# The last layer's full 3x3 convolution, computed by minimal filtering over pairs of rows

## The diff under test

The full convolution works on pairs of output rows. For each pair four "points" are formed from four input rows (d0-d2, d1+d2, d2-d1, d1-d3) and four combinations of the three weight rows (w0, (w0+w1+w2)/2, (w0-w1+w2)/2, w2); each point is convolved over the three horizontal taps only, and the two output rows are m0+m1+m2 and m1-m2-m3. VectorE makes the row combinations (transform, eight units of 4 operations), the two inner weight combinations (weight_points) and, with one copy by ScalarE, the output rows. The two halves of the image (r = 0 and 1) go to the two column halves of the array, in two parts. The result is written into Z at once, and the first differences D are made from Z.

The diff, without the new semaphores and the allocations of mid and wg:

```diff
--- before.py
+++ after.py
@@ -2423,7 +2423,10 @@
     PW = W + 2
     HALF = TILES // 2
     PH = H // 2 + 2
-    FULL_ORDER = (0, 2, 1, 3)
+    POINTS3 = 4
+    UR = 8
+    UNITS = [(part, c, r) for part in range(2) for c in range(CC) for r in range(2)]
+    U_ORDER = (0, 2, 1, 3, 4, 5, 6, 7)
     TILE_ORDER = (0, 1, 4, 5, 2, 3, 6, 7)
     ROUND_ORDER = (4, 0, 5, 1, 6, 2, 3, 7)
     with ExitStack() as ctx:
@@ -2436,6 +2439,9 @@
         D = sb("D3", [P, 2, PH, PW], F32)
         own = sb("own3", [P, ROUNDS - 1, HALF, NT], F32)
         Z = sb("Z3", [P, HALF, NT], F32)
         w2s = sb("w2s", [P, CC, 9, EX], F32)
         w2h = sb("w2h", [P, ROUNDS - 1, 9, EX], F32)
         b2c = sb("b2c", [P, 1], F32)
@@ -2453,7 +2459,20 @@
         banks = [ctx.enter_context(nc.psum_tensor(f"bank3_{i}", [P, NT], F32)) for i in range(6)]
         banks += [first.pm, first.pt[:, :, :].rearrange("p c n -> p (c n)")]
 
+        flat = [T[:, :, :].rearrange("p c n -> p (c n)") for T in (A, xn)]
+        US = POINTS3 * UR * PW
+        U_HOME = [flat[0][:, 0:US], flat[0][:, US:2 * US], flat[0][:, 2 * US:3 * US], flat[1][:, 0:US], flat[1][:, US:2 * US], flat[1][:, 2 * US:3 * US],
+                  flat[0][:, 2 * US:3 * US], flat[1][:, 0:US]]
+        Us = [u.rearrange("p (k h w) -> p k h w", k=POINTS3, w=PW) for u in U_HOME]
+
         w_in = sem("l3_w_in")
         pads_zero = sem("l3_pads")
         xn_ready = sem("l3_xn")
         xn1_ready = sem("l3_xn1")
@@ -2491,15 +2510,25 @@
 
         def z_count(k, j):
 
-            return FULL_ORDER.index(j) + 1 if k == 0 else HALF + 2 * (k - 1) + 1 + j % 2
+            return 2 * k + 1 + j % 2
 
         def d_count(k, t):
 
+            if k == 0:
+                return 2 if t in (0, 1, 4, 5) else 4
             upto = order(k)[:order(k).index(t) + 1]
-            return k * (TILES + 2) + len(upto) + (3 in upto) + (4 in upto)
+            return 4 + (k - 1) * (TILES + 2) + len(upto) + (3 in upto) + (4 in upto)
 
         def relu_count(k, t):
-            return k * TILES + order(k).index(t) + 1
+            if k == 0:
+                return 2 if t in (0, 1, 4, 5) else 4
+            return 4 + (k - 1) * TILES + order(k).index(t) + 1
+
+        def kept_count(k, t):
+
+            if k == 0:
+                return 0
+            return (k - 1) * TILES + order(k).index(t) + 1
 
         @block.sync
         def _(sp):
@@ -2543,8 +2572,8 @@
                 act.wait_ge(s1_done, t + 1)
                 nc.scalar.activation(B[:, 0, 1 + t * TR:1 + (t + 1) * TR, 1:1 + W], as_rows(banks[4 + t % 2 * 2][:, :]), ACT.Relu,
                                      bias=first.bias[:, 0:1]).then_inc(b_act, 1)
-                for k in range(2):
-                    last = nc.scalar.activation(own[lanes(t % 2), k, t // 2, :], banks[4 + t % 2 * 2][lanes(k), :], ACT.Relu,
+                for k, to, at in ((0, t // 4, t % 4), (1, t % 2, t // 2)):
+                    last = nc.scalar.activation(own[lanes(to), k, at, :], banks[4 + t % 2 * 2][lanes(k), :], ACT.Relu,
                                                 bias=first.bias[lanes(k), 0:1])
                 last.then_inc(own_act, 1)
 
@@ -2560,7 +2589,15 @@
             for c in range(CC):
                 nc.scalar.activation(X[:, c, :], X[:, c, :], ACT.Identity, scale=twice[:, c:c + 1], bias=cols[:, 1, c:c + 1]).then_inc(y_ready, 1)
             act.wait_ge(w_in, 16 * LOADS)
-            for k in range(ROUNDS):
+            for part in range(2):
+                act.wait_ge(z_done, part + 1)
+                nc.scalar.activation(mid[:, 0, :], banks[4 * part + 1][:, :], ACT.Copy).then_inc(mid_ready, 1)
+                act.wait_ge(y_rows, 2 * (part + 1))
+                for r in range(2):
+                    t = 4 * r + 2 * part
+                    nc.scalar.activation(A[lanes(0), 0, t * NT:(t + 2) * NT].rearrange("p (t n) -> p t n", t=2), Z[lanes(r), 2 * part:2 * part + 2, :],
+                                         ACT.Relu, bias=b2c[lanes(r), 0:1]).then_inc(relu_ready, 1)
+            for k in range(1, ROUNDS):
                 for t in order(k):
                     j, h = divmod(t, 2)
                     act.wait_ge(z_done, z_count(k, j))
@@ -2588,25 +2625,26 @@
 
             pe.wait_ge(w_in, 16 * LOADS)
             pe.wait_ge(pads_zero, PADS + 1)
-            for j in FULL_ORDER:
-                pe.wait_ge(b_act, min(2 * j + 3, TILES))
-                pe.wait_ge(b_dve, min(2 * j + 3, TILES))
+            pe.wait_ge(wg_step, 4)
+            pe.wait_ge(own_act, TILES)
+            pe.wait_ge(own_dve, TILES)
+
+            def point_weights(p, c, dx):
+
+                return w2s[:, c, 2 * p + dx, :] if p in (0, 3) else wg[:, p - 1, c, dx, :]
+
+            for part in range(2):
                 for c in range(CC):
-                    for tap in range(9):
-                        dy, dx = divmod(tap, 3)
-                        for h in range(2):
-                            t = 2 * j + h
-                            last = nc.tensor.matmul(banks[j][lanes(h), :], w2s[:, c, tap, :],
-                                                    B[:, c, t * TR + dy:t * TR + dy + TR, dx:dx + W],
-                                                    start=(c == 0 and tap == 0), stop=(c == CC - 1 and tap == 8), tile_position=(0, h * EX))
-                last.then_inc(z_done, 1)
-
-            pe.wait_ge(mat_step, MAT_STEPS)
-            pe.wait_ge(own_dve, TILES)
-            for c in range(CC):
-                last = nc.tensor.matmul(banks[7][:, c:c + 1], MT3[0:1, CC, c * P:(c + 1) * P], one[0:1, 0:1], start=True, stop=True)
-            last.then_inc(col_done, 1)
-
+                    for r in range(2):
+                        n = UNITS.index((part, c, r))
+                        pe.wait_ge(u_step, POINTS3 * (U_ORDER.index(n) + 1))
+                    for p in range(POINTS3):
+                        for dx in range(3):
+                            for r in range(2):
+                                last = nc.tensor.matmul(banks[4 * part + p][lanes(r), :], point_weights(p, c, dx),
+                                                        Us[UNITS.index((part, c, r))][:, p, :, dx:dx + W], start=(c == 0 and dx == 0),
+                                                        stop=(c == CC - 1 and dx == 2), tile_position=(0, r * EX))
+                    last.then_inc(z_done if c == CC - 1 else m_point, 1)
             for k in range(ROUNDS - 1):
                 for part in range(2):
                     for dy in (1, 0, 2):
@@ -2616,8 +2654,8 @@
                         elif part == 0 and dy == 0:
                             pe.wait_ge(d_ready, max(d_count(k, t) for t in (2, 3, 6)))
                         elif part == 1 and dy == 1:
-                            pe.wait_ge(d_ready, (k + 1) * (TILES + 2))
-                            pe.wait_ge(relu_ready, (k + 1) * TILES)
+                            pe.wait_ge(d_ready, max(d_count(k, t) for t in range(TILES)))
+                            pe.wait_ge(relu_ready, max(relu_count(k, t) for t in range(TILES)))
                         for dx in range(3):
                             tap = 3 * dy + dx
                             for r in range(2):
@@ -2626,13 +2664,20 @@
                                     row = (2 * part + h) * TR + dy
                                     last = nc.tensor.matmul(banks[j][lanes(h), :], w2h[lanes(r), k, tap, :], D[lanes(r), k % 2, row:row + TR, dx:dx + W],
                                                             start=(tap == 3), stop=False, tile_position=(r * EX, h * EX))
-                    pe.wait_ge(kept, max(relu_count(k, t) for t in ((0, 1, 4, 5), (2, 3, 6, 7))[part]))
+                    pe.wait_ge(y_rows, 4)
+                    if k:
+                        pe.wait_ge(kept, max(kept_count(k, t) for t in ((0, 1, 4, 5), (2, 3, 6, 7))[part]))
                     for r in range(2):
                         j = 2 * r + part
                         for h in range(2):
                             last = nc.tensor.matmul(banks[j][lanes(h), :], ident[lanes(r), lanes(r)], Z[lanes(r), 2 * part + h, :],
                                                     start=False, stop=True, tile_position=(r * EX, h * EX))
                     last.then_inc(z_done, 1)
+                if k == 0:
+                    pe.wait_ge(mat_step, MAT_STEPS)
+                    for c in range(CC):
+                        last = nc.tensor.matmul(banks[7][:, c:c + 1], MT3[0:1, CC, c * P:(c + 1) * P], one[0:1, 0:1], start=True, stop=True)
+                    last.then_inc(col_done, 1)
 
             pe.wait_ge(ccol_ready, 1)
             for n, t in enumerate(TILE_ORDER):
@@ -2655,6 +2700,32 @@
                 nc.vector.tensor_scalar(out=xn[:, 1, t * NT:(t + 1) * NT], in0=X[:, 1, t * NT:(t + 1) * NT], scalar1=cols[:, 0, 1:2],
                                         scalar2=cols[:, 1, 1:2], op0=ALU.mult, op1=ALU.add).then_inc(xn1_ready, 1)
 
+            def transform(n):
+
```

(80 more changed lines are left out.)

## The computation

```python
def _L3_conv_ref(x, w1, b1, w2, b2, w3, b3):
    EXPAND, CHANNELS = 64, 256
    depth_batch = CHANNELS // EXPAND
    def step1(A, i):                      # 1x1, 256 -> 64 channels
        Z = _conv(A, w1, 'VALID') + b1
        return (lax.dynamic_update_slice(A, Z, (0, 0, 0, i * EXPAND)), None)
    def step2(A, i):                      # 3x3, 256 -> 64 channels
        Z = _conv(A, w2, 'SAME') + b2
        return (lax.dynamic_update_slice(A, Z, (0, 0, 0, i * EXPAND)), None)
    def step3(A, i):                      # 1x1, 256 -> 1 channel
        Z = _conv(A, w3, 'VALID') + b3
        return (lax.dynamic_update_slice(A, Z, (0, 0, 0, i)), None)
    A = x
    A, _ = lax.scan(step1, A, jnp.arange(depth_batch))
    A = jax.nn.relu(A)
    A, _ = lax.scan(step2, A, jnp.arange(depth_batch))
    A = jax.nn.relu(A)
    A, _ = lax.scan(step3, A, jnp.arange(CHANNELS))
    return A + x

# --- layer 3 (conv_preact) ---
x = x + _L3_conv_ref(_gn(x), L3_conv_w1, L3_conv_b1, L3_conv_w2, L3_conv_b2, L3_conv_w3, L3_conv_b3)
```

## Where the time went without the edit

| | us |
|---|---|
| median of 3 runs | 2451.85 (2447.29 to 2455.01) |
| the profiled execution | 2458.9, span 2457.1 |
| TensorE busy over the span | 2250.5 (92%) |
| VectorE busy | 1956.9 (80%) |
| ScalarE busy | 1416.9 (58%) |
| mean granted TensorE clock | 0.959 |

### Its profile

One profiled execution on the slowest core, in us unless ns is written; L12 is line 12 of the kernel. 1 busy time (PEld: TensorE's weight loads), 2 busy tenths in 40 slices (PEclk: granted clock), 3 DMA queues, 4 the chain that ended last, 5 costly groups with the idle time before them and its releaser, 6 DMA issues. The chain is left out here.

```text
span 2457.1 us, 54639 instructions
## 1 busy us (share of the span) xinstructions
PE 2250.5 (92%) x20658; PEld 1029.6 (42%) x20659; DVE 1956.9 (80%) x2289; ACT 1416.9 (58%) x1887; POOL 297.8 (12%) x298
## 2 busy tenths in 40 slices
PE   4979999999799999999999999997996897977999
PEld 1434344444343333333333333333544566865333
DVE  5999889798799999999999999995994335835312
ACT  5342324320499999999999999981322114833522
POOL 4000000000000000000000000001550423643000
PEclk9989999999899999999999999998997898987999
DMA  5010012100610000000000000006212455434101
GB/s 222 1 22 32 15 42 50 44 18 1 130 39 10 11 11 11 11 10 11 11 11 10 11 10 11 11 2 244 113 32 84 150 173 192 147 126 137 27 1 69
DMA packets 90331, 139.01 MB, mean 57 GB/s; under 512 B 35425, under 2 KB 67297, under 8 KB 87649
## 3 DMA queue, kind: packets, MB, share of 16 engines
q1 hardware_dynamic: 80608, 104.07, 13.3%
q0 software_dynamic: 9472, 31.47, 4.2%
HBM read 88.32 MB, written 47.19 MB: 55 GB/s over the span
## 5 line engine op out<-in xcount | busy, mean ns | idle before, releaser
L1201 ACT ACTIVATE prob<-S 128x1024 f32<-128x1024 f32 x1024 | 951.4, 1069 | 63.3 <-PE S L1236 54.4
L1340 DVE TENSOR_TENSOR acc<-acc,prob 128x1024 f32<-128x1024 f32 x800 | 927.9, 1229 | 3.8 <-ACT prob L1201 3.8
L1236 PE MATMUL S<-Qst,Kst 128*32 128x512 f16 x8216 | 544.0, 382 | 22.9 <-ACT prob L1201 15.4
L1262 PE MATMUL PO<-prob,V 128*32 128x512 f32 x4096 | 534.7, 597 | 5.7 <-DVE X L1309 5.7
L1236 PEld LDWEIGHTS S<-Qst,Kst 128*32 128x32 f16 x8216 | 216.9, 97 | 473.4 <-issue 225.8
L435 PE MATMUL PT<-xflat,wreg 128*128 128x512 f16 x1440 | 317.1, 382 | 0.0
L847 DVE SCALAR_TENSOR_TENSOR X<-qpad,wd,X 128x1024 f32<-128x1024 f32 (+2 forms) x192 | 231.8, 1277 | 9.3 <-ACT X L542 8.8
L389 PE MATMUL PT<-xflat,wreg 128*128 128x512 f16 x960 | 220.4, 390 | 14.3 <-DVE wreg L788 8.2
L435 PEld LDWEIGHTS PT<-xflat,wreg 128*128 128x128 f16 x1440 | 140.4, 97 | 179.4 <-issue 8.1
L1262 PEld LDWEIGHTS PO<-prob,V 128*32 128x32 f32 x4096 | 126.8, 111 | 110.7 <-DVE X L1309 9.6
L1177 POOL TENSOR_TENSOR X<-X,rsum 128x512 f32 (+1 forms) x16 | 32.5, 2032 | 991.7 <-DVE rsum L1324 991.7
(11 more groups left out here) (322 smaller groups left out, 2444.2 us busy)
## 6 DMA issues: line engine op xcount, KB each, us to landing
qkv_by_expert<-qkvy SPq DMA_DIRECT2D x40, 384.0 KB, 3.1
Qst<-q_parts SPq DMA_DIRECT2D x68, 128.0 KB, 2.8
Kst<-k_parts SPq DMA_DIRECT2D x32, 256.0 KB, 12.8
wreg<-L_conv_W_dram SPq DMA_DIRECT2D x2, 3200.0 KB
qkvw<-qkv_w_dram SPq DMA_DIRECT2D x2, 3072.0 KB, 15.5
attended_by_expert<-zeros SPq DMA_DIRECT2D x5, 1024.0 KB, 32.4
projxs<-attended_by_expert SPq DMA_DIRECT2D x40, 128.0 KB, 2.1
X<-x_dram SPq DMA_DIRECT2D x4, 1024.0 KB, 8.5
```

Of the source, the lines that this page charges most:

```text
L1201: nc.scalar.activation(prob[:, k % PRING, :, :], S[:, k % RING, :, :], ACT.Exp, scale=SPLIT2).then_inc(exp_done, 1)
L1236: last = nc.tensor.matmul(S[r:r + HD, k % RING, hh, :], Kst[:, g * HG + h, m * P + r:m * P + r + HD], Qst[:, g, h, :], start=True, stop=True)
L1262: last = nc.tensor.matmul(PO[h * HD:(h + 1) * HD, :], V[:, m, (g * HG + h) * HD:(g * HG + h + 1) * HD], prob[:, u % PRING, h % 2, :], star ...
L1340: nc.vector.tensor_tensor(dst, a, prob[:, (g * UN + u) % PRING, :, :], ALU.add).then_inc(dve_add, 1)
```

## Measured

The edit hardly moved the run time (-0.43%).

| | before | after |
|---|---|---|
| median of 19 runs, us | 2453.81 (2447.29 to 2457.26) | 2443.65 (2440.67 to 2449.09) |
| span of the profiled execution, us | 2457.1 | 2442.7 |
| end of the first step to start of the third, us | 114.99 | 104.34 |

The ratio is 0.9957, with a 95% interval of 0.9951 to 0.9963: 10.2 us faster by the medians. The last line of the table is measured in the two traces, from the end of TensorE's last first-step matmul (2308.90 before, 2305.99 after) to its first third-step matmul (2423.89 and 2410.33). It holds all that the change touches on TensorE, and it differs by 10.65 us. What lies ahead of it varies from one execution to the next: the last layer's first matmul starts at 2278.53 us before and at 2276.10 after, and in a second trace of the changed kernel at 2278.89.

What follows compares the result with a forecast made beforehand. TensorE was taken as the last layer's path, running without a gap. Terms: -20.7 + 4.1 + 1.2 + 0.3 + 2.8 = -12.3 us, giving 2439.5 us, range 2434 to 2446.

Steps and rivals of the forecast that it cites:

- two thirds of the matmuls would take two thirds of the time: Last layer's full convolution: 96 matmuls instead of 144 take 41.3 us, so 20.7 us leave TensorE's path.
- The late start of the convolution: Ahead of the convolution, TensorE waits for two VectorE evictions (0.75 + 0.74 us) and the third transform (2.5): about 4.1 us.
- The clock: Behind the 4.1 us gap ahead of the convolution, the granted clock may fall, costing up to 2.9 us; 1.2 counted.
- worst case: Two-row stride doubles transform time: start +2.5, seam +5, first step +4, slow clock after each gap; about 2454 us; slower 0.04.
- The seam: Between the convolution's parts, last transforms wait for the first result: about 10.3 us against 10.3 of matmuls, 0.3 lost.
- The end: After the second part, a 5.4 us result chain with only three taps (2.65 us) beneath it: 2.8 us lost.
- The chain by which VectorE builds the third step's matrix: After the second part's result chain, VectorE's 5 us matrix chain fits behind, before the next part's result.
- The later rounds: Rounds after the first, in the last layer: they keep their work.

## Afterwards

### Why the prediction was right, and which of its terms was not

The kernel became 10.2 us faster (ratio 0.9957, 0.9951 to 0.9963) because the full convolution needs 96 matmuls in place of 144, which takes 20.5 us off TensorE, the path of this layer; half of that came back as two idle times, 4.3 and 2.1 us, and as the slower clock behind each, 1.7 us and 1.7 us. The first idle time lies ahead of the convolution, where TensorE waits for VectorE; the second in the first round, where it waits for the convolution's result. The sum by the trace: -20.5 + 4.3 + 1.7 + 2.1 + 1.7 = -10.7 us, against -10.65 measured between the first step's end and the third step's start (114.99 us before, 104.34 after).

- That two thirds of the matmuls would take two thirds of the time was right. The forecast was 41.3 us; with both idle times and the slow clock removed the convolution took 41.50, where nine taps took 61.96.
- The late start of the convolution was right: forecast 4.1 us, from two evictions (VectorE's copies of the last tile's result out of PSUM) and the four operations of the third transform at 0.63 us each, and measured 4.31. With the third transform moved ahead of the last tile's evictions it was 1.22 us.
- The clock was the term that was mis-sized. The forecast's sum counted 1.2 us, for the first idle time alone and with doubt; a slow clock behind each idle time stood only in its worst case. It was 1.7 us behind the first and another 1.7 behind the second, 3.4 together. That the slow matmuls are the clock is shown by the granted clock, which stood at 0.50 while they ran and at 1.00 elsewhere in the convolution and the rounds, and by its size: the clock was low for 3.4 us in the convolution, and half of that is 1.7.
- That the first idle time brings the first fall is shown too. The clock fell in all four traces in which that idle time was 4.3 to 4.5 us, one of them of the old nine-tap convolution with the late start alone put in (64.25 us in place of 61.96). It stayed at 1.00 when matmuls of no use filled 3.5 us of the same idle time, with VectorE and ScalarE as busy as before, and also when the idle time was cut to 1.2 us. With both idle times filled, the time from the first step's end to the third step's start was 100.9 us in place of 104.3.
- What decides over the second fall is not shown. The clock fell behind the 2.1 us of idle time in both traces of the changed kernel, and not behind the same 2.1 us when the first idle time had been cut to 1.2.
- The seam, the wait of the second part's last matmuls for transforms that VectorE makes only after the first part's result, was forecast at 0.3 us, with 10.3 us of VectorE work against 10.3 us of matmuls. It cost nothing: the last transform ended at 2342.83 us, and the matmuls that read it began at 2342.98, with no break.
- The end, the first round's wait for the second part's result, was forecast at 2.8 us and was 2.1: VectorE's four passes over PSUM took 0.69 us each and started 0.66 us apart on average, where 0.75 was assumed. The chain by which VectorE builds the third step's matrix did move behind it without cost.
- The later rounds kept their work, as forecast.

The misses, 2.2 us too little for the clock, 1.0 too much for seam and end, and 0.2 too little each for the start and the convolution, make up the way from the forecast -12.3 us to the -10.7 of the trace; the medians say -10.2. That two of them went the other way made the forecast look closer than its clock term was. The forecast time, 2439.5 us, was the sum taken off 2451.85 us, the median of three runs of the old kernel; its 19 runs gave 2453.81, and that is 2.0 of the 4.2 us by which the measured 2443.65 lies above it. The strongest case against it, that the two-row stride would double VectorE's transforms, didn't happen: four operations took 2.57 us, and 2.5 had been forecast.

The Trainium skill, page "TensorE: Matmul & The Clock Gate", section "Part 1: The HAM clock gate (the "warmup" mystery)", says that the chip judges TensorE's activity in a window that is free-running, so that the moment of a switch varies from run to run. The traces agree: in one execution of the changed kernel the clock fell 5.2 us after the last matmul and cost 1.7 us, and in another, behind the same 4.31 us of idle time, it fell 2.1 us after it and cost 2.3.

### What to carry to other kernels

When fewer matmuls are bought with operations on VectorE that stand between a stage's last matmul and the next one's first, count the idle time, and behind each idle time of 2 us or more a possible fall of the clock, here 1.7 to 2.4 us. Look first for matmuls that need nothing of what is being waited for: an order in which such matmuls came ahead of the wait, and an input made one tile earlier, gave back 8.8 of the 10 us lost here. With both, the trace shows a gain of 19.5 us in place of 10.65 (one timed run each: 2436.15 us against 2455.96 before), with not one operation less.

### What the runs showed of the hardware

The granted clock can fall after matmuls have resumed: in the first trace of the changed kernel it was 1.00 during the whole 4.31 us of idle time and fell about 1 us into the convolution. In the second trace it fell 2.1 us into the same idle time. In these traces a fall cost half of the time for which matmuls ran at the low level: 1.7 us for 3.4 us of matmuls, and 2.3 us for 4.6. And 2.13 us of idle time were enough for a fall in both traces of the changed kernel, and not in the one with a shorter first idle time; which of the two it will be was not to be read from its length.
